# Decoder layer: products of four heads next to each other, a third pair of score banks, and two running sums for the expert rows

**Trace summary.** One profiled execution on the slowest core, in us unless ns is written; L12 is line 12 of the kernel. 1 busy time (PEld: TensorE's weight loads), 2 busy tenths in 40 slices (PEclk: granted clock), 3 DMA queues, 4 the chain that ended last, 5 costly groups with the idle time before them and its releaser, 6 DMA issues.

```text
span 3489.7 us, 48105 instructions
## 1 busy us (share of the span) xinstructions
PE 3204.6 (92%) x16128; PEld 1812.7 (52%) x16128; DVE 2749.7 (79%) x7327; ACT 629.3 (18%) x1033; POOL 1331.7 (38%) x1189
## 2 busy tenths in 40 slices
PE   7999999899999999899998999989989899898995
PEld 4664457544465435754456444564446644475432
DVE  4249886898868988699886998869887798878975
ACT  1321022200221013210132101321012200122011
POOL 3004542146422554126541264403634046331564
PEclk9999998999999999899998999989999899989998
DMA  4116643266423664137542474415734157332654
GB/s 148 40 38 195 223 134 113 79 193 224 127 90 117 194 210 122 60 118 227 184 122 75 132 261 139 126 63 164 264 128 130 55 179 254 120 116 77 190 164 123
DMA packets 214520, 498.61 MB, mean 143 GB/s; under 512 B 90000, under 2 KB 91408, under 8 KB 212208
## 3 DMA queue, kind: packets, MB, share of 16 engines
q0 software_dynamic: 150016, 281.21, 26.5%
q1 hardware_dynamic: 64240, 214.08, 17.7%
HBM read 734.14 MB, written 8.39 MB: 213 GB/s over the span
## 4 chain that ended last, share of the span: by engine, by line
PE 63%; DVE 28%; issue 3%; DMA 2%; ACT 2%; POOL 1%; SPq 0%; DVEq 0%; ACTq 0%; POOLq 0%
PE S L667 10%; PE OM L656 9%; PE T L656 8%; DVE y L1105 5%; PE T L412 4%; PE OM L419 4%; PE S L478 3%; DVE rowsG L1058 3%; PE OM L597 3%; DVE top1i L1013 3%; PE S L531 2%; PE OM L625 2%; PE T L625 2%; PE T L597 2%; PE S L473 2%
## 5 line engine op out<-in xcount | busy, mean ns | idle before, releaser
L1248 POOL DMA_INDIRECT rowsG<-table_dram,idx x1024 | 1130.3, 1104 | 1305.4 <-DVE y L1105 856.8
L1058 DVE CUSTOM_DVE_ANT_0 rowsG<-rowsG,x 128x512 f32<-128x512 f32 x1024 | 698.6, 728 | 85.5 <-DMA rowsG<-table_dram,idx 50.7
L1105 DVE SCALAR_TENSOR_TENSOR y<-rowsG,gvalid,y 128x512 f32<-128x512 f32 x944 | 715.2, 758 | 25.4
L667 PE MATMUL S<-ring,qT 128*128 128x512 f32 x1024 | 463.9, 596 | 33.4 <-DVE qT L1144 32.6
L656 PE MATMUL T<-actT,ring 128*128 128x512 f32 x1024 | 450.7, 593 | 0.0
L656 PE MATMUL OM<-actT,ring 128*128 128x512 f32 x1024 | 449.9, 592 | 0.0
L667 PEld LDWEIGHTS S<-ring,qT 128*128 128x128 f32 x1024 | 191.5, 190 | 291.2 <-issue 230.0
L656 PEld LDWEIGHTS OM<-actT,ring 128*128 128x128 f32 x1024 | 194.6, 190 | 244.9 <-issue 244.9
L656 PEld LDWEIGHTS T<-actT,ring 128*128 128x128 f32 x1024 | 193.9, 190 | 242.0 <-issue 241.1
L412 PE MATMUL T<-xT,ring 128*128 128x512 f32 x512 | 245.5, 630 | 14.6 <-DMA ring<-pieces_dram 14.6
L938 DVE TENSOR_REDUCE nmax<-S 128x2 f32<-128x1024 f32 (+3 forms) x256 | 196.0, 818 | 34.5 <-PE S L491 31.0
(11 more groups left out here) (179 smaller groups left out, 4278.3 us busy)
## 6 DMA issues: line engine op xcount, KB each, us to landing
ring<-pieces_dram SPq DMA_DIRECT2D x336, 512.0 KB, 4.5
rot<-actT SPq DMA_DIRECT2D x128, 128.0 KB, 2.1
rowsG<-table_dram,idx POOLq DMA_INDIRECT x1024, 4.7
xT<-x_feat_dram SPq DMA_DIRECT2D x8, 1024.0 KB, 8.6
xres<-x_tok_dram SPq DMA_DIRECT2D x8, 1024.0 KB, 11.9
out_dram<-y POOLq DMA_DIRECT2D x32, 256.0 KB, 2.7
ctxT<-ctx_feat_dram SPq DMA_DIRECT2D x8, 240.0 KB, 12.5
bo_all<-rows_dram SPq DMA_DIRECT2D x2, 256.0 KB, 5.5
```

Source lines behind the costliest of these rows:

```text
L667: last = mm(accs[t], lhsT=hid[k % 2][:, t * P:(t + 1) * P], rhs=w, start=(k == 0), stop=(k == CHUNKS - 1))
L1058: return v.tensor_tensor_reduce(out=rowsG[:, g % SLOTS, 0:D], in0=rowsG[:, g % SLOTS, 0:D], in1=x2[:, t, :], scale=1.0, scalar=0.0, op0=AL ...
L1105: ins = v.scalar_tensor_tensor(out=y3[:, t, :], in0=rowsG[:, g % SLOTS, D:EROW], scalar=gvalid[:, t, e:e + 1], in1=base, op0=ALU.mult, op1 ...
L1248: g.indirect_dma_start(out=rowsG[:, n % SLOTS, :], out_offset=None, in_=table, in_offset=bass.IndirectOffsetOnAxis(ap=idx[:, t, e:e + 1], ...
```

**Old kernel.**

| what | value |
| --- | --- |
| time, median of 3 | 3492.22 us |
| profiled execution: time / span | 3491.45 us / 3489.7 us |
| mean granted TensorE clock | 0.946 |
| TensorE (PE) busy | 3204.6 us, 92% |
| VectorE (DVE) busy | 2749.7 us, 79% |
| ScalarE (ACT) busy | 629.3 us, 18% |
| chain that ended last, by engine | PE 63%, DVE 28%, issue 3%, ACT 2%, DMA 2% |
| its share of the weighted adds, L1105 | 5% |
| all weighted adds, L1105 | 944, 715.2 us busy |
| maxima of self-attention, L938 | 256, 196.0 us busy |

**Task.**

```python
# self-attention, per head; cross-attention alike, over 120 keys
scores = jnp.einsum('bhqd,bhkd->bhqk', q, k) * SCALE + add_mask
attn = jax.nn.softmax(scores, axis=-1)
out = jnp.einsum('bhqk,bhkd->bhqd', attn, v)
...
# experts: 4 heads x 8 rows for each token
down = down_embed[indices]
up = up_embed[indices]
w = jnp.einsum('btd,bthkd->bthk', hidden_states, down)
w = jax.nn.silu(w) * jax.nn.softmax(scores, axis=-1)
experts_states = jnp.einsum('bthk,bthkd->btd', w, up)
mlp = jax.nn.silu(hidden_states @ Wg.T) * (hidden_states @ Wu.T) @ Wd.T
return mlp + experts_states
```

**Patch.** The score products for the maxima and the turned score products are ordered by span first and head second, so that the four heads' products over equal columns stand next to each other; a step's products begin when the maxima of both pairs of the step before are taken. The turned scores rotate through three pairs of banks (S0, S1, T) and wait for the exponential of the first pair of the step before only. The weighted rows are added into two tiles in turn, each add waiting for the one two before it, and the two are added at a tile's end. The counter `rows_used` counts single rows.

```diff
+        y3odd = sb("y3odd", [P, D])
...
+        def turned_pair(d, h):
+
+            return (S[0], S[1], T)[(PAIRS * d + h) % 3]
...
-                elif a < SELF_STEPS:
-                    pe.wait_ge(nmax_ready, at(b, MAXIMA, max_count(a - 1, h)))
...
-                    spans, _ = max_spans(kind)
-                    for t, lo, hi in spans:
-                        mm(bank[:, lo:hi], lhsT=qT[r:r + 32, c, t * P:(t + 1) * P], rhs=kT[r:r + 32, c, 0:(t + 1) * P],
-                           start=(lo == 0), stop=False)
...
+                if 0 < a < SELF_STEPS:
+                    pe.wait_ge(nmax_ready, at(b, MAXIMA, max_count(a - 1, PAIRS - 1)))
+                if a >= SELF_STEPS + 2:
+                    pe.wait_ge(nmax_ready, at(b, MAXIMA, max_count(a - 2, PAIRS - 1)))
+                heads = [(h, i, 64 * h + 32 * i, score_bank(a, h, i)) for h in range(PAIRS) for i in range(2)]
...
+                for t, lo, hi in spans:
+                    for h, i, r, bank in heads:
+                        keys_ = kT[r:r + 32, c, 0:hi - lo] if a < SELF_STEPS else k2T[r:r + 32, c, :]
+                        mm(bank[:, lo:hi], lhsT=qT[r:r + 32, c, t * P:(t + 1) * P], rhs=keys_, start=(lo == 0), stop=False)
...
-                for h in range(PAIRS):
-                    if d > 0:
-                        pe.wait_ge(p_ready, at(b, 2 * ATT_STEPS, 2 * (d - 1) + h + 1))
...
+                if d > 0:
+                    pe.wait_ge(p_ready, at(b, 2 * ATT_STEPS, max(1, 2 * d - 1)))
+                heads = [(h, i, 64 * h + 32 * i, turned_pair(d, h)) for h in range(PAIRS) for i in range(2)]
...
+                for j, lo, hi in spans:
+                    for h, i, r, pair in heads:
+                        k = kT[r:r + 32, c, j * P:(j + 1) * P] if d < SELF_STEPS else k2T[r:r + 32, c, :]
+                        mm(pair[0:keys_, i, lo:hi], lhsT=k, rhs=qT[r:r + 32, c, N - (hi - lo):N], start=False, stop=False)
...
-                    ins = v.scalar_tensor_tensor(out=y3[:, t, :], in0=rowsG[:, g % SLOTS, D:EROW],
-                                                 scalar=gvalid[:, t, e:e + 1], in1=base, op0=ALU.mult, op1=ALU.add)
-                    if e % 2 == 0:
-                        link(ins)
...
+                    if not first_of_tile:
+                        dve.wait_ge(rows_used, at(b, GATHERS, g - 1))
+                    row, weight = rowsG[:, g % SLOTS, D:EROW], gvalid[:, t, e:e + 1]
+                    if first_of_tile and e == 1:
+                        v.tensor_scalar(y3odd[:, :], row, weight, None, ALU.mult).then_inc(rows_used, 1)
                     else:
-                        ins.then_inc(rows_used, 1)
+                        dst = y3[:, t, :] if e % 2 == 0 else y3odd[:, :]
+                        base = x2[:, t, :] if first_of_tile and q < NOW_UNITS else dst
+                        v.scalar_tensor_tensor(out=dst, in0=row, scalar=weight, in1=base, op0=ALU.mult,
+                                               op1=ALU.add).then_inc(rows_used, 1)
+                    if e == EH * TOPK - 1:
+                        dve.wait_ge(rows_used, at(b, GATHERS, g + 1))
+                        link(v.tensor_tensor(y3[:, t, :], y3[:, t, :], y3odd[:, :], ALU.add))
```

More of the change, by code:

```diff
@@ L447, in project_v, with scores_for_max @@
                     last.then_inc(proj_done, 1)
-            def scores_of_pair(b, a, h):
+            def scores_for_max(b, a):
                 c, kind = step_of(a)
[L452 to L456, removed]
-                elif a < SELF_STEPS:
-                    pe.wait_ge(nmax_ready, at(b, MAXIMA, max_count(a - 1, h)))
-                if a < SELF_STEPS and kind == 0 and h == 0:
+                if a == 0 and not earlier(b):
+                    pe.wait_ge(const_ready, 1)
+                if a == 0 and earlier(b):
+                    pe.wait_ge(acc_taken, at(b, TT, 0))
+                if a < SELF_STEPS and kind == 0:
@@ L460, in scores_of_pair @@
                     pe.wait_ge(rope_ready, at(b, 8, 2 * c + 2))
+                if a == SELF_STEPS:
+                    pe.wait_ge(k2_ready, at(b, 1, 1))
                 if a >= SELF_STEPS:
[L462 to L475, removed]
-                    spans, _ = max_spans(kind)
-                    for t, lo, hi in spans:
-                        mm(bank[:, lo:hi], lhsT=qT[r:r + 32, c, t * P:(t + 1) * P], rhs=kT[r:r + 32, c, 0:(t + 1) * P],
-                           start=(lo == 0), stop=False)
@@ L481, in mask_pair @@
[L481 to L486, removed]
-                        last = mm(bank[:, 0:LKV], lhsT=hugeb[:, :], rhs=maskb[:, :], start=False, stop=True)
-                        continue
-                    spans, _ = max_spans(kind)
[L490 to L493, removed]
@@ L495, in scores_for_max @@
-            def scores_for_max(b, a):
-                for h in range(PAIRS):
-                    scores_of_pair(b, a, h)
-                for h in range(PAIRS):
-                    mask_pair(b, a, h)
+                    pe.wait_ge(q2_ready, at(b, CC, c + 1 if c == 0 else CC))
+                if 0 < a < SELF_STEPS:
+                    pe.wait_ge(nmax_ready, at(b, MAXIMA, max_count(a - 1, PAIRS - 1)))
+                if a >= SELF_STEPS + 2:
+                    pe.wait_ge(nmax_ready, at(b, MAXIMA, max_count(a - 2, PAIRS - 1)))
@@ new lines, in scores_for_max @@
+                heads = [(h, i, 64 * h + 32 * i, score_bank(a, h, i)) for h in range(PAIRS) for i in range(2)]
+                if a < SELF_STEPS:
+                    spans, _ = max_spans(kind)
+                else:
+                    spans = [(t, t * LKV, (t + 1) * LKV) for t in range(TT)]
+                for t, lo, hi in spans:
+                    for h, i, r, bank in heads:
+                        keys_ = kT[r:r + 32, c, 0:hi - lo] if a < SELF_STEPS else k2T[r:r + 32, c, :]
+                        mm(bank[:, lo:hi], lhsT=qT[r:r + 32, c, t * P:(t + 1) * P], rhs=keys_, start=(lo == 0), stop=False)
@@ new lines, in scores_for_max @@
+                for h, i, r, bank in heads:
+                    if a < SELF_STEPS:
+                        for t, lo, hi in spans:
+                            last = mm(bank[:, hi - P:hi], lhsT=identh[:, :], rhs=maskh[:, :], start=False,
+                                      stop=(hi == spans[-1][2]))
+                    else:
+                        last = mm(bank[:, 0:LKV], lhsT=hugeb[:, :], rhs=maskb[:, :], start=False, stop=True)
+                    if i == 1:
+                        last.then_inc(a_done, 1)
@@ new lines, in turned_scores @@
+                heads = [(h, i, 64 * h + 32 * i, turned_pair(d, h)) for h in range(PAIRS) for i in range(2)]
+                spans = key_spans(kind)[0] if d < SELF_STEPS else [(0, 0, N)]
+                for j, lo, hi in spans:
+                    for h, i, r, pair in heads:
+                        mm(pair[0:keys_, i, lo:hi], lhsT=pick[r:r + 32, c, 0:keys_], rhs=nmaxT[r:r + 32, N - (hi - lo):N],
+                           start=(lo == 0), stop=False)
+                for j, lo, hi in spans:
+                    for h, i, r, pair in heads:
+                        k = kT[r:r + 32, c, j * P:(j + 1) * P] if d < SELF_STEPS else k2T[r:r + 32, c, :]
+                        mm(pair[0:keys_, i, lo:hi], lhsT=k, rhs=qT[r:r + 32, c, N - (hi - lo):N], start=False, stop=False)
@@ new lines, in turned_scores @@
+                for h, i, r, pair in heads:
+                    for j, lo, hi in spans:
+                        if d < SELF_STEPS:
+                            last = mm(pair[:, i, lo:lo + P], lhsT=maskh[:, :], rhs=identh[:, :], start=False,
+                                      stop=(j == spans[-1][0]))
+                        else:
+                            last = mm(pair[0:LKV, i, 0:P], lhsT=maskb[:, :], rhs=hugeb[:, :], start=False, stop=True)
+                    if i == 1:
+                        last.then_inc(s_done, 1)
@@ L741, in _ @@
                               start=(h == 0 and e == 0), stop=(h == EH - 1 and e == TOPK - 1))
-                    if e % 2 == 1:
-                        last.then_inc(rows_used, 1)
+                    last.then_inc(rows_used, 1)
         @block.scalar
@@ L773, in exps @@
                     width = key_spans(step_of(d)[1])[1] if d < SELF_STEPS else N
-                    nc.scalar.activation(probs[d % 2][0:keys_, h, :, 0:width], S[h][0:keys_, :, 0:width],
+                    nc.scalar.activation(probs[d % 2][0:keys_, h, :, 0:width], turned_pair(d, h)[0:keys_, :, 0:width],
                                          ACT.Exp).then_inc(p_ready, 1)
@@ L888, in _ @@
                 if q >= NOW_UNITS + 2:
-                    act.wait_ge(rows_used, at(NB - 1, GATHERS // 2, (q - 1) * TOPK // 2))
+                    act.wait_ge(rows_used, at(NB - 1, GATHERS, (q - 1) * TOPK))
                 act.wait_ge(weights_ready, q - NOW_UNITS + 1)
@@ L1097, in expert_step @@
                     e += h * TOPK
[L1098 to L1104, removed]
```

(22 more changed lines are left out.)

**Forecast.** Three stretches were said to matter, with TensorE gapless in the MLP, where nothing could be earned. Terms of 40, 22, 8 and 26 us sum to about 96, taken as 92: 3400 us, 8 times in 10 between 3350 and 3445.

**Outcome.** The edit saved 4.4% of the run time.

The changed kernel takes 3336.75 us (median of 4, 3335.43 to 3341.83) against 3492.96 us for the kernel before in the same session (median of 4): a ratio of 0.9555, 95% interval 0.9538 to 0.9571, or 156 us less. That is faster than the stated range allowed.

The account below looks back on a forecast made before the run.

Parts of the forecast that it names:

- the cross maxima: Cross-attention maxima's score products: four heads side by side bring a step from about 4.5 to 3.7 us, 26 us in all.
- the saving of 0.8 us a step: Cross-attention maxima: step from about 4.5 to 3.7 us, counted as 0.8 x 4 x 8 = 26 us.
- if the clock stays up, a little more: Cross-attention maxima: a gain slightly above the forecast 26 us should the clock stay up; no size given.
- The adds: VectorE's sums of weighted rows: two alternating sums start adds 0.63 us apart, not 0.79; 35 plus 15 minus 10, 40 us.
- The products of two key tiles: Scores for maxima and turned scores: sixteen instructions from 1.77 to 1.07 us, 45 us if all counted; half taken, 22 us.
- the third pair of banks: Turned scores: the next scores can start before the second exponential is done, 8 us.
- The rival that would have made it slower: Self steps: waiting for both pairs' maxima idles TensorE 1.1 us in each of 96, losing 106 us, about 3506 us; slower 0.04.
- The feed-forward block: MLP stretch: TensorE works there without a gap, so the change can earn nothing.

**Why the prediction was wrong in its size.**

The direction was right, but the forecast was 92 us less (3400 us, range 3350 to 3445) and the measurement 156 us less (3336.75 us). The miss of 64 us is no more than what one term fell short, the cross maxima (26 us forecast, 96 measured).

**The cross maxima (forecast 26 us, measured 96 us).** This is the main cause of the outcome: with the order of these products alone changed in the kernel before, it took 3386.4 us (107 us less), and with that order alone undone in the changed kernel, 3432.9 us. The step that failed is the saving of 0.8 us a step, put on a step of 4.5 us: the four steps took 18.2 us before and 7.1 us after, 2.8 us less each. No working stood behind the 0.8, and two things went wrong in it. First, the overlap was sized too small. The 32 instructions of 2.79 us were read as half a step; four heads times four token tiles times two instructions a product are 32, so they were a whole one. With the four heads side by side they take 1.17 us, not the 3.7 us that the forecast gave a step, and the stretch then ends at VectorE's 10.7 us of maxima: 11.45 us in all. Second, the clock was taken as something that lies outside the change ("if the clock stays up, a little more"). It was the larger part. The 4.5 us were the mean of steps of 2.95, 4.30, 5.50 and 5.40 us at granted clocks of 1.00, 0.68, 0.50 and 0.50 (1.00 and 0.50 are its two levels, 2.4 and 1.2 GHz), so most of their length above 2.95 us was the clock. Over the stretch it was 0.64 before and 1.00 after.

What keeps it up was tried in the old order. With two dense products of 128 partitions that nobody reads added ahead of three of the four steps, the stretch went from 23.61 to 21.11 us a batch at a clock of 1.00, and the kernel from 3493.5 to 3465.8 us (one run), although it did 45 us more work. With the same two products over 32 partitions the stretch took 33.76 us at 0.60 and the kernel 3574.5 us (one run). Less the filler's own 5.6 us, the clock was 8.1 us a batch and the overlap 4.1 us, by estimate 65 and 32 us in eight batches. The two rows of one and the same work, 2.79 us at the full clock and 5.08 us at the halved one, lay open before the change, and they priced this.

**The adds (forecast 40 us, measured 26 us).** That two alternating sums take away the wait of each add for the one before was right. They start 0.66 us apart after, not 0.63 as forecast, against 0.79 before: 0.12 us less each, not 0.16. Alone in the kernel before, the two sums brought it from 3493.5 to 3467.9 us. Their gain sits in the turned self scores (15 us), the norms (15 us) and the self maxima (4 us); 8 us were given back in cross-attention, at a lower granted clock.

**The products of two key tiles and the third pair of banks (forecast 22 + 8 us, measured 27 us for the turned scores alone).** The sum came out near the forecast, but by luck, as the reading under it failed for one half. The forecast took 1.77 us for sixteen score instructions as the price of going head by head, and 1.07 us as what four heads side by side would take, for the maxima and the turned scores alike. In the self maxima the old order cost nothing: the kernel before ran the same sixteen in 1.17 us wherever it did not wait, against 1.15 us after, and the 1.77 us held a wait for VectorE's maxima of the step before. With everything changed that stretch gave 3.7 us in eight batches. The turned scores, with both the new order and the third pair of banks put alone into the kernel before, brought 27 us (3494.3 to 3467.4 us); how that splits between the two was not run.

**The rival that would have made it slower** was that scores wait for the maxima of both pairs, 1.1 us in each of 96 self steps. The wait is there, but at 0.56 us and in four of the twelve steps of a batch, and one longer wait in each batch grew by 0.7 to 1.4 us. All of TensorE's waits for the self maxima rose from 24.6 to 52.7 us, which in the main replaces busy time instead of adding to it; only in the first batch is the stretch longer by more than 0.2 us. There it is 1.6 us: behind a wait that had grown to 2.35 us the granted clock was 0.50.

**The feed-forward block** was forecast to gain nothing, and did: 1343.3 and 1344.4 us.

**What to carry to other kernels.**

Where a stretch shows a low granted clock while TensorE is hardly idle, price the clock as part of what a change does to the work, and look for two rows of the same instructions at the two levels: their difference times the count is what is at stake. Put long runs of products over 32 partitions four side by side, each on its own partitions (eight instructions a head went from 2.79 to 1.17 us for the four heads; with four instructions a head nothing was gained, 1.17 and 1.15 us), and ask which engine's busy time is next, since it gives the new length. Before a long row is taken as the price of an order, look for shorter rows of the same instructions, and for a wait inside it. Count the instructions of a step from the code before a row is called half of it.

**What the runs showed of the hardware that was not expected.**

- In the cross maxima the granted clock fell with TensorE busy for 22.98 of 23.61 us (0.64), and with the heads side by side it stayed up with it busy for only 8.97 of 11.45 us (1.00 in seven batches of eight, 0.86 in the other). In this stretch idle time was not what lowered it; the dense and the thin filler (1.00 and 0.60) show that it turned on how many partitions the products covered. Elsewhere in the same traces it was also low behind idle time: 5.27 us idle ahead of the fifth batch's self maxima, then 0.50.
- Adding 45 us of dense products whose result is overwritten made the kernel 28 us faster (one run); the same instructions over 32 partitions made it 80 us slower (one run).
- Two adds of 128 x 512 on VectorE that do not wait for each other start 0.66 us apart with a duration of 0.74 us each; with a wait between them, 0.79 us apart.
- In the old order the cross maxima of a batch took 22.1, 23.6 or 25.2 us, at clocks of 0.69, 0.64 and 0.59, with the same instructions. The kernel before had 23.6 us in every batch. Its sum of 188.9 us became 192.3 with the two sums alone, 193.8 with the turned scores alone and 185.9 with both and the self maxima reordered, so no part of the change can be said to lengthen it.
